# Int32 quantised values without a zero point in an adaptive-norm FFN kernel, with a reordered range of the product's inputs

**Profile.** How to read it: one execution, slowest core, us unless ns; L and a number is a source line. 1 busy time by engine, 2 the same in 40 slices (tenths; PEclk the granted TensorE clock), 3 DMA queues, 4 the chain that set the end, 5 groups by cost and what they waited for, 6 DMA issues and landing times.

```text
span 1125.6 us, 14382 instructions
## 1 busy us (share of the span) xinstructions
PE 886.9 (79%) x5467; PEld 487.0 (43%) x5467; DVE 823.3 (73%) x978; ACT 547.2 (49%) x474; POOL 67.5 (6%) x75
## 2 busy tenths in 40 slices
PE   7869998699999999987999998000000499999998
PEld 7668887544444444443444443000000244444443
DVE  3596999789787788598777789897799445555553
ACT  1103332362333333476877876598796423333330
POOL 2514421000000000000000000000000000000000
PEclk9969999899999999998999999555555699999999
DMA  9787688004332242457688685769983133333331
GB/s 341 270 244 233 183 248 235 1 2 176 132 140 102 102 168 93 168 186 278 260 326 320 263 325 220 273 241 424 424 358 117 61 112 116 117 118 116 118 118 47
DMA packets 64681, 218.79 MB, mean 194 GB/s; under 512 B 4800, under 2 KB 20544, under 8 KB 50560
## 3 DMA queue, kind: packets, MB, share of 16 engines
q1 hardware_dynamic: 64640, 218.26, 53.4%
HBM read 119.54 MB, written 98.70 MB: 194 GB/s over the span
## 4 chain that ended last, share of the span: by engine, by line
PE 67%; issue 16%; DVE 12%; ACT 3%; DMA 1%; SPq 0%; POOL 0%; DVEq 0%; ACTq 0%; POOLq 0%
PE bank L1603 31%; PE bank L1664 20%; PE bank L1529 5%; PE bank L1616 3%; PE bank L1450 2%; PE bank L1620 1%; PE bank L1500 1%; DVE sb_st_hi L994 1%; DVE sb_st_lo L995 1%; PE bank L1485 1%; DVE sb_arena L877 1%; DMA sb_arena<-in_x_turned 1%; ACT sb_arena L1291 1%; DVE sb_arena L1031 1%; DVE sb_st_hi L893 1%
## 5 line engine op out<-in xcount | busy, mean ns | idle before, releaser
L1603 PE MATMUL bank<-sb_arena 128*128 128x512 f16 x1920 | 420.0, 380 | 4.6 <-ACT sb_arena L1266 4.2
L1603 PEld LDWEIGHTS bank<-sb_arena 128*128 (+1 forms) x1920 | 187.2, 98 | 227.8 <-ACT sb_arena L1266 5.2
L1664 PE MATMUL bank<-sb_wd_region,sb_arena 128*128 128x512 f16 x1056 | 229.9, 381 | 0.0
L1664 PEld LDWEIGHTS bank<-sb_wd_region,sb_arena 128*128 128x128 f16 x1056 | 103.9, 98 | 125.7 <-issue 2.4
L1652 PE MATMUL bank<-sb_dgS,sb_ones 128*128 128x128 f32 x8 | 3.2, 498 | 186.3 <-DVEq L1125 186.3
L1249 ACT ACTIVATE sb_arena<-bank,sb_gS 128x512 f32<-128x512 f32 x88 | 60.5, 687 | 151.3 <-PE bank L1603 130.0
L994 DVE TENSOR_REDUCE sb_st_hi<-sb_arena 128x1 f32<-128x2048 f32 x44 | 100.2, 2278 | 2.2 <-ACT sb_arena L1249 2.2
L995 DVE TENSOR_REDUCE sb_st_lo<-sb_arena 128x1 f32<-128x2048 f32 x44 | 100.2, 2276 | 0.0
L1529 PE MATMUL bank<-sb_wd_region,sb_arena 128*128 128x128 f16 x1536 | 94.7, 223 | 0.0
L1529 PEld LDWEIGHTS bank<-sb_wd_region,sb_arena 128*128 128x128 f16 x1536 | 92.3, 100 | 4.2 <-issue 0.6
L1385 ACT ACTIVATE sb_arena<-sb_arena 128x2816 f16<-128x2816 f32 x16 | 40.8, 2550 | 87.9 <-DVE sb_arena L1103 87.9
(11 more groups left out here) (172 smaller groups left out, 1038.9 us busy)
## 6 DMA issues: line engine op xcount, KB each, us to landing
gate_raw<-sb_arena SPq DMA_DIRECT2D x11, 2048.0 KB, 6.3
sb_arena<-gate_raw SPq DMA_DIRECT2D x22, 1024.0 KB, 7.4
gated_raw<-sb_arena SPq DMA_DIRECT2D x20, 1024.0 KB, 4.1
sb_arena<-gated_raw SPq DMA_DIRECT2D x20, 1024.0 KB, 8.9
up_raw<-sb_arena SPq DMA_DIRECT2D x9, 2048.0 KB, 9.2
sb_arena<-up_raw SPq DMA_DIRECT2D x18, 1024.0 KB, 10.7
product_raw<-sb_arena SPq DMA_DIRECT2D x10, 1024.0 KB, 8.8
sb_arena<-product_raw SPq DMA_DIRECT2D x16, 640.0 KB, 6.1
```

The source lines that it names most:

```text
L1603: last = T.matmul(dst, lhs, rhs_of(xh * KT + k), start=(n == 0), stop=(n == 3 * KT - 1))
L1664: last = T.matmul(bank[s * DT + t][:, :], hd[:, s, o_:o_ + P], wdT[:, m, wh], start=(n == 0), stop=(n == 3 * MT - 1))
```

**Starting point.**

- time, median of 3 runs: 1128.05 us (1127.26 to 1130.71)
- the profiled execution: its own time / its span: 1127.38 / 1125.6 us
- PE busy: 886.9 us (79%)
- DVE busy: 823.3 us (73%)
- ACT busy: 547.2 us (49%)
- idle of PE before L1652 (row scales, ahead of the down projection): 186.3 us
- chain that ended last, by engine: PE 67%, issue 16%, DVE 12%, ACT 3%
- DMA over the span: 218.79 MB, mean 194 GB/s

**Reference program.**

```python
def block_qdq_weight(w, block=32, bits=4): ...      # 4-bit weights, one scale per 32

def act_qdq(x, bits=16):
    qmax = 2 ** bits - 1
    mn = jnp.minimum(jnp.min(x), 0.0)               # over the whole tensor
    mx = jnp.maximum(jnp.max(x), 0.0)
    scale = jnp.maximum((mx - mn) / qmax, 1e-12)
    zp = jnp.clip(jnp.round(-mn / scale), 0, qmax)
    q = jnp.clip(jnp.round(x / scale) + zp, 0, qmax)
    return (q - zp) * scale

xq = act_qdq(x)                                     # x: the convolution's output
up = act_qdq(einsum('bsh,ih->bsi', xq, wu))         # inner size 1376
gate = act_qdq(einsum('bsh,ih->bsi', xq, wg))
sig = fixed_qdq(sigmoid(gate), 1 / 65536)
gate = act_qdq(gate * sig)
o = act_qdq(gate * up)
return einsum('bsi,hi->bsh', o, wd)
```

**Change tried.** Every quantised tensor is now made in one ScalarE pass, `x / scale` written as int32, with no zero point; the scale's inverse is lowered where needed so that the range's ends stay inside. The two factors have two int32 buffers each. The sigmoid's quantisation moves from ScalarE to VectorE for all tiles. The gated range (S) is sent to GpSimd ahead of up's (U) and is finished first. The last range pass of up is split into 1,536 and 512 columns. The high part of a down chunk releases its matmuls before the low part is there, and the diagonal of the row scales is made early. The convolution's output is written already in the order of the projection's rows.

```diff
-            def known_range(which, n, k=None, negated=()):
+            def range_begin(which, n):
...
+            def range_end(which, k=None, negated=()):
...
+                ch(V.tensor_scalar(recip, ends, SMALL, None, ALU.max))
...
+                ch(V.reciprocal(recip, recip))
...
-                ch.then(V.tensor_scalar(par(which, ZP), r[:, 1:2], par(which, INV), MAGIC, ALU.mult, ALU.add))
-                ch.then(V.tensor_scalar(par(which, ZP), par(which, ZP), MAGIC, None, ALU.subtract))
+                ch.then(V.tensor_scalar(zero_point, r[:, 1:2], par(which, INV), None, ALU.mult))
+                ch(V.tensor_scalar(limit[:, 0:1], zero_point, -1.0, QMAX + 0.5, ALU.mult, ALU.add))
+                ch(V.tensor_scalar(limit[:, 1:2], zero_point, 0.5, None, ALU.add))
...
+                ch.then(V.scalar_tensor_tensor(limit, limit, BELOW, recip, ALU.mult, ALU.mult))
+                ch.then(V.tensor_scalar(par(which, INV), par(which, INV), limit[:, 0:1], limit[:, 1:2], ALU.min, ALU.min))
...
                 dve.wait_ge(xq_q, c + 1)
-                V.tensor_scalar(hi, by_row(xq[:, s]), par(X, ZP), VDN, ALU.subtract, ALU.mult).then_inc(xq_hi, 1)
...
-                V.tensor_scalar(xv[:, s], xq[:, s], par(X, ZP), VDN, ALU.subtract, ALU.mult).then_inc(xq_v, 1)
+                V.tensor_scalar(hi, xi[:, s], VDN, None, ALU.mult).then_inc(xq_hi, 1)
                 dve.wait_ge(xq_hi, c + 1)
-                V.tensor_tensor(lo, by_row(xv[:, s]), hi, ALU.subtract).then_inc(xq_lo, 1)
+                V.scalar_tensor_tensor(lo, xi[:, s], VDN, hi, ALU.mult, ALU.subtract).then_inc(xq_lo, 1)
...
-                V.tensor_scalar(nv[:, half], gq, -1.0, par(G, ZP), ALU.mult, ALU.add).then_inc(s_nv, 1)
...
-                if quantise:
-                    dve.wait_ge(s_sig, n + 1)
-                    V.tensor_scalar(sq, sig, SIG_ONE, None, ALU.mult).then_inc(s_sq, 1)
+                dve.wait_ge(s_sig, n + 1)
+                V.tensor_scalar(sq, sig, SIG_ONE, None, ALU.mult).then_inc(s_sq, 1)
...
-            raw_range(MT - 1, 1, ubuf, 1, u_ev, u_rd)
-            dve.wait_ge(u_rd, 2 + MT)
-            known_range(U, 2 * MT, negated=((NZP, ZP),))
-            dve.sem_inc(s_par, 1)
             dve.wait_ge(s_pr, 2 * MT)
...
-            known_range(S, 0, k=vm[:, 3:4], negated=((NINV, INV),))
+            range_begin(S, 0)
+            last_from = (CHUNKS - 1) * NC
+            for col, lo, hi in ((2 * MT - 1, HALF, last_from), (2 * MT, last_from, TOK)):
+                dve.wait_ge(u_ev, (MT - 1) * CHUNKS + hi // NC + 4)
+                ch(V.tensor_reduce(st_hi[:, col:col + 1], ubuf[:, 1, lo:hi], AX.X, ALU.max))
+                ch(V.tensor_reduce(st_lo[:, col:col + 1], ubuf[:, 1, lo:hi], AX.X, ALU.min))
+            range_begin(U, 2 * MT + 1)
+            range_end(S, k=vm[:, 3:4], negated=((NINV, INV),))
+            dve.sem_inc(s_par, 1)
+            range_end(U)
             dve.sem_inc(s_par, 1)
 
             def product(k, half, dst):
                 n = k * 2 + half
-                dve.wait_ge(s_q2g, n + 1)
-                dve.wait_ge(s_po, n + 2)
-                V.tensor_scalar(vg, qg[:, half], par(S, ZP), None, ALU.subtract).then_inc(s_vg2, 1)
-                settle_wait(dve, (s_vg2, n + 1), (s_vu2, n + 1))
-                V.tensor_tensor_reduce(dst, vg, vu[half], 1.0, st2[:, 1:2], ALU.mult, ALU.max,
+                settle_wait(dve, (s_q2g, n + 1), (s_q2u, n + 1))
+                V.tensor_tensor_reduce(dst, vg[:, half], vu[:, half], 1.0, st2[:, 1:2], ALU.mult, ALU.max,
                                        st2[:, 1:2]).then_inc(s_po, 1)
...
-                V.tensor_scalar(vd, qd, par(O, ZP), VDN, ALU.subtract, ALU.mult).then_inc(s_dv, 1)
...
-                V.tensor_tensor(hd[:, s, CH:2 * CH], vd, hd[:, s, 0:CH], ALU.subtract).then_inc(s_dlo, 1)
+                V.scalar_tensor_tensor(hd[:, s, CH:2 * CH], vd, VDN, hd[:, s, 0:CH], ALU.mult, ALU.subtract)\
+                    .then_inc(s_dlo, 1)
...
-            for t in range(KT):
-                ch.then(V.tensor_scalar(dgS[:, :], ident, dS[:, t:t + 1], None, ALU.mult))
-                dve.sem_inc(s_dg, 1)
-                dve.wait_ge(s_row, t + 1)
+            dve.wait_ge(s_row, KT)
...
+            def gate_factor(half, gate):
+                A.activation(vg[:, half], gate, ACT.Copy, scale=par(S, NINV)).then_inc(s_q2g, 1)
+
+            def up_factor(half, up):
+                A.activation(vu[:, half], up, ACT.Copy, scale=par(U, INV)).then_inc(s_q2u, 1)
+
             def factors(k, half, gate, up):
-                n = k * 2 + half
-                settle_wait(act, (s_po, n + 1))
-                A.activation(qu[:, half], up, ACT.Identity, bias=par(U, ZP), scale=par(U, INV)).then_inc(s_q2u, 1)
...
-                A.activation(qg[:, half], gate, ACT.Identity, bias=par(S, ZP), scale=par(S, NINV)).then_inc(s_q2g, 1)
-                settle_wait(act, (s_q2u, n + 1))
-                A.activation(vu[half], qu[:, half], ACT.Identity, bias=par(U, NZP)).then_inc(s_vu2, 1)
+                settle_wait(act, (s_po, k * 2 + half + 1))
+                up_factor(half, up)
+                gate_factor(half, gate)
...
             def down(c, s):
-                pe.wait_ge(s_dlo, c + 1)
+                pe.wait_ge(s_dhi, c + 1)
...
                     for m in range(MT):
-                        for vh, wh in ((0, 0), (0, 1), (1, 0)):
...
+                        for wh in range(2):
+                            T.matmul(dst, hd[:, s, m * DC + t * P:m * DC + (t + 1) * P], wdT[:, m, wh],
+                                     start=(m == 0 and wh == 0), stop=False)
+                    pe.wait_ge(s_dlo, c + 1)
```

More of the change, by code:

```diff
@@ L47 @@
 NB = H // BLK
-MAGIC = 1.5 * 2.0 ** 23
+SMALL = 1e-30
+BELOW = 1.0 - 2.0 ** -21
 QMAX = 65535.0
@@ L316, in build @@
         prod = kept[:, 0].rearrange("p (a b) -> p a b", a=2)
[L317 to L321, removed]
+        vg = at(O_A + 32 * KB, [2, HALF], I32)
+        vu = at(O_A + 48 * KB, [2, HALF], I32)
         o = O_A
@@ L358, in build @@
         bank = [ctx.enter_context(nc.psum_tensor(f"bank{i}", [P, 512], F32)) for i in range(8)]
-        X, G, U, S, O = range(5)
-        SC, INV, ZP, NSC, NINV, NZP = 0, 1, 2, 3, 4, 12
+        X, G, S, U, O = range(5)
+        SC, INV, ZP, NSC, NINV = range(5)
         def par(which, col):
@@ L653, in _ @@
             for half in range(2):
-                sp.wait_ge(s_q2g, 1 + half)
+                sp.wait_ge(s_q2u, 1 + half)
                 load_factor(ud_v, 1, half, uin, s_pin)
@@ L946, in known_range @@
                 dve.sem_inc(s_st, 1)
+            def range_end(which, k=None, negated=()):
                 dve.wait_ge(s_red, which + 1)
-                r = rg[:, which, 5:7]
+                ends, r, limit, recip = red[:, which, :], rg[:, which, 5:7], rg[:, which, 12:14], rg[:, which, 14:16]
                 d, q, e, f, n_ = (rg[:, which, 7 + j:8 + j] for j in range(5))
-                ch.then(V.tensor_scalar(r, red[:, which, :], 0.0, 1.0 if k is None else k, ALU.max, ALU.mult))
+                zero_point = par(which, ZP).bitcast(I32)
+                ch(V.tensor_scalar(recip, ends, SMALL, None, ALU.max))
+                ch.then(V.tensor_scalar(r, ends, 0.0, 1.0 if k is None else k, ALU.max, ALU.mult))
+                ch(V.reciprocal(recip, recip))
                 ch.then(V.tensor_tensor(d, r[:, 0:1], r[:, 1:2], ALU.add))
@@ L961, in known_range @@
                 if k is not None:
-                    ch.then(V.tensor_scalar(par(which, INV), par(which, INV), k, None, ALU.mult))
+                    ch(V.tensor_scalar(par(which, INV), par(which, INV), k, None, ALU.mult))
+                ch.settle()
+                ch.then(V.scalar_tensor_tensor(limit, limit, BELOW, recip, ALU.mult, ALU.mult))
+                ch.then(V.tensor_scalar(par(which, INV), par(which, INV), limit[:, 0:1], limit[:, 1:2], ALU.min, ALU.min))
                 for dst, src in negated:
@@ L964, in known_range @@
                     ch.then(V.tensor_scalar(par(which, dst), par(which, src), -1.0, None, ALU.mult))
-            known_range(X, STEPS + 1)
-            ch.then(V.tensor_scalar(gS[:, :], gS[:, :], par(X, SC), 1.0 / (WUP * VDN), ALU.mult, ALU.mult))
+            range_begin(X, STEPS + 1)
+            range_end(X)
             dve.sem_inc(s_par, 1)
+            V.tensor_scalar(gS[:, :], gS[:, :], par(X, SC), 1.0 / (WUP * VDN), ALU.mult, ALU.mult).then_inc(s_gsc, 1)
             def x_halves(c, s):
-                cols = slice(c * NC, (c + 1) * NC)
-                hi, lo = (xT[:, KT * h:KT * (h + 1), cols].rearrange("p r (q o) -> p q r o", o=CHAN) for h in range(2))
-                by_row = lambda v: v.rearrange("p (q r o) -> p q r o", r=KT, o=CHAN)
+                hi, lo = (xT[:, KT * h:KT * (h + 1), c * NC:(c + 1) * NC] for h in range(2))
@@ L1015, in _, with gated @@
             dve.wait_ge(g_rd, MT)
-            known_range(G, 2 * MT, negated=((NSC, SC),))
+            range_begin(G, 2 * MT)
```

(97 more changed lines are left out.)

91 lines of the change are left out of this document (30 added, 61 removed).

**After the run.** Run time went down by 2.9%.

| | before | after |
|---|---|---|
| time, median | 1127.99 us (4 runs) | 1095.13 us (1094.44 to 1096.83, 4 runs) |
| ratio | | 0.9707, 95% interval 0.9687 to 0.9726 |
| span of the profiled execution | 1125.6 us | 1095.0 us |
| PE / DVE / ACT busy | 886.9 / 823.3 / 547.2 us | 884.9 / 759.9 / 467.9 us |

What follows compares the result with a forecast made beforehand. The stretch without TensorE work, from up's last evacuation to the first down matmul, was taken to bound the kernel. Savings of 12 + 18 + 9 - 1 + 2 = 40 us gave 1088 us, range 1077 to 1102.

Steps and rivals of the forecast that it cites:

- The passes of the product stage: Between first and last product pass: engines at 4.8 us per half instead of 6.2, only first three and last four tiles gain, 18 us.
- The start of the down projection: First quantised chunk to first down matmul: zero-point conversion, low part and row scales leave the path, 9 us off.
- The head of the stretch: Up's last evacuation to first product pass: shorter range passes, no conversions, one range computation overlapping ScalarE, 12 us off.
- The up projection: In the up projection, some of TensorE's small waits go, 2 us off.
- The longer range arithmetic: Ahead of the down projection, longer range arithmetic gives back 1 us of the gain.
- The down projection, predicted unchanged: Down projection to the end: starts earlier but is no shorter, so the time follows one for one.
- The strongest way to a slower kernel: Product stage: int32 halves ScalarE's speed, 22 halves cost 44 us more, about 1145 us; chance of slower 0.03.

**Why the prediction was right in sum and wrong in one term.**

The kernel went from 1128 to 1095 us (ratio 0.9707, 0.9687 to 0.9726). The forecast was 1088 us, a fall of 40. The main cause of the gain is the stretch between the two projections, in which TensorE has no work: there one ScalarE pass of 2.0 us and one VectorE pass of 1.3 us per half tile fell away, which counts outside the part that is bound by bytes. That took the body of this stretch, from the first product pass to the last, from 142.0 to 123.8 us. With such passes put back as dummies, alone, the kernel took 1118.7 us, 23.6 us more: 19.9 in the body and 3.4 ahead of the first product, where the old kernel had hidden a pass and the dummies don't. The second cause is the start of the down projection, 15.3 us before and 5.5 after: with its old order put back alone the kernel took 1103.45 us, 8.3 us more. These two parts make 28 of the 30.6 us between the two profiled executions. The range of the forecast, 1077 to 1102 us, was wide enough to hold a term of 12 us that did not come; that the total lies in it says nothing for this term.

**The passes of the product stage: 18 us predicted, 18.2 us in the traces.** The prediction said that the engines alone could go at 4.8 us per half instead of 6.2, but that the middle tiles stay at 15 us each, as 6.3 MB at more than 410 GB/s take that long. The timeline of the kernel after shows the product pass of one half of three tiles:

```profile
755.35 2.35 DVE L1068 CUSTOM_DVE_ANT_0 sb_arena<-sb_arena,sb_st 128x2048 f32<-128x2048 int32 x1 [4.21 <-DMA product_raw<-sb_arena]
...
770.51 2.35 DVE L1068 CUSTOM_DVE_ANT_0 sb_arena<-sb_arena,sb_st 128x2048 f32<-128x2048 int32 x1 [5.19 <-DMA product_raw<-sb_arena]
...
785.33 2.35 DVE L1068 CUSTOM_DVE_ANT_0 sb_arena<-sb_arena,sb_st 128x2048 f32<-128x2048 int32 x1 [4.84 <-DMA product_raw<-sb_arena]
```

15.2 and 14.8 us per tile, where 6.3 MB at the 426 GB/s of this stretch are 14.8 us; before, the same half of three tiles started at 765.93, 780.82 and 795.66 us, 14.9 and 14.8 us. Engines that were 1.3 us faster per half changed nothing there, the time went into waits. Two runs show what the limit is. With a second buffer for the products the wait for stores turned into a wait for loads and the kernel took 1093.4 us, within the interval of the kernel with one. With half of each factor's bytes not loaded it took 1080.2 us (one run), and the body fell from 123.8 to 109.8 us. So in these tiles it is bytes at about 426 GB/s, and the store named as the releaser is only the transfer that happened to be last in the queue. The Trainium skill, HBM Reference, section "Specifications (TRN2)", gives about 425 GB/s for a core that streams alone, bounded by its 16 DMA engines; the 426 GB/s of this stretch agree.

**The start of the down projection: 9 us predicted, 9.8 us in the traces.** The low part (3.1 us), the row scales (4.7 us) and the zero-point pass (1.7 us) left the path. The run with the old order put back has 13.3 us there, 7.8 us for the first two, and 2.0 us remain for the third.

**The head of the stretch: 12 us predicted, 0.2 us measured. This is the step that failed.** The prediction said that from up's last evacuation to the first product pass two full range passes would shrink to two over 512 columns, that the conversion ahead of each gated half would go, and that one range computation would overlap ScalarE. It counted 18 us for this stretch, up to the start of the zero-point pass at 723.35 us; the product itself started at 725.38 us, 20.0 us behind the evacuation. The shorter passes come to some 3.4 us and the overlapped computation to 3, which leaves more than 5 us to the conversions; the one conversion next to this stretch, at 700.93 us, was over before the evacuation ended. So that part could only come by an earlier VectorE, and the split too needs VectorE to be ready for the first 1,536 columns before the last 512 arrive. It was not, neither before nor after. The kernel before, in which the evacuation ended at 705.41 us:

```profile
710.21 2.28 DVE L994 TENSOR_REDUCE sb_st_hi<-sb_arena 128x1 f32<-128x2048 f32 x1
```

The kernel after, VectorE in the timeline:

```profile
704.11 2.35 DVE L1029 CUSTOM_DVE_ANT_0 sb_arena<-sb_arena,sb_st 128x2048 f32<-128x2048 int32 x1 [0.19 <-DVE sb_arena L1027]
...
706.89 1.75 DVE L1056 TENSOR_REDUCE sb_st_hi<-sb_arena 128x1 f32<-128x1536 f32 x1 [0.17 <-DVE sb_vm L1050]
708.56 1.74 DVE L1057 TENSOR_REDUCE sb_st_lo<-sb_arena 128x1 f32<-128x1536 f32 x1
710.22 0.68 DVE L1056 TENSOR_REDUCE sb_st_hi<-sb_arena 128x1 f32<-128x512 f32 x1
710.82 0.68 DVE L1057 TENSOR_REDUCE sb_st_lo<-sb_arena 128x1 f32<-128x512 f32 x1
```

The last evacuation ended at 701.4 us, and VectorE began its range passes at 706.9, with all columns waiting: 5.5 us behind the evacuation, where it had been 4.8 us behind. Four passes then end 4.6 us later, which two full ones of 2.3 us also would. The overlapped range computation did save 3 us, but 1.7 us went back: the first product now waits for two ScalarE gate passes and one up pass, 6.0 us from the gated range to the product instead of 4.3. Together that is the 0.2 us. Of the 9.4 us by which the profiled execution missed the forecast fall of 40, this stretch makes 11.8; the other terms gave 2.4 us more than they were put at. With the old order of the ranges put back alone the kernel took 1094.7 us (1093.1 to 1098.6), not told apart from 1095.1: what this part of the edit gives here is too small to see. As VectorE comes last in both kernels, the line between this stretch and the up projection matters little: for both together 14 us were forecast, and the first product started 4.2 us earlier.

Why VectorE is late is partly shown. The conversion did go (1.3 us per half), but the int32 values now share memory with the gated values, so ScalarE waits until a store has landed before it can quantise. The kernel after:

```profile
682.06 2.00 ACT L1276 ACTIVATE sb_arena<-sb_arena,sb_rg 128x2048 int32<-128x2048 f32 x1 [6.60 <-DMA gated_raw<-sb_arena]
...
686.56 1.23 DVE L1027 TENSOR_SCALAR sb_arena<-sb_arena 128x2048 uint16<-128x2048 f32 x1 [4.80 <-ACT sb_arena L1282]
```

With buffers of their own for the last five halves VectorE finished 2.8 us earlier, the stretch from the last evacuation to the first product was 16.8 us instead of 19.8, and the kernel took 1093.7 us, not told apart from 1095.1. So the shared memory accounts for some 3 us; why VectorE is late by the rest stays open.

**The small terms.** The up projection was to give 2 us. Both projections gave 5.6: from TensorE's first projection matmul to up's last evacuation it was 485.2 us before (220.17 to 705.41) and 479.6 after (221.72 to 701.36), and 479.2 to 479.9 us in the traces of all six variants of the kernel after. The total of 4.0 us up to the evacuation is smaller because the projections began 1.6 us later, and that start scatters, from 221.2 to 226.0 us in the variants. TensorE's idle time ahead of the projections' matmuls fell from 4.6 to 0.4 us. Another 2.9 us lie in the last evacuation, which ended 3.7 us behind the last matmul before and 0.8 us after. Before, ScalarE had stood still there for VectorE's zero-point conversion (L1031):

```profile
702.25 2.00 ACT L1291 ACTIVATE sb_arena<-sb_arena,sb_rg 128x2048 f32<-128x2048 f32 x1 [2.99 <-DVE sb_arena L1031]
704.16 1.25 ACT L1266 ACTIVATE sb_arena<-bank,sb_uS 128x512 f32<-128x512 f32 x2
```

Against this, one of TensorE's waits for VectorE, at 518 us, grew from 5.8 to 6.9 us. The longer range arithmetic cost 0.6 us where 1 was said. The down projection, predicted unchanged, took 1.0 us more. A table of the kernel after by stretches (us, PE, PEld, DVE, ACT and POOL busy, granted clock, DMA share, GB/s) shows where it began:

```profile
859.00:864.00 5.00, 4.65 (x11) 1.60 (x12) 3.09 (x1) 1.74 (x3) 0.00 (x0) 0.50 0.15 50
864.00:869.00 5.00, 5.00 (x22) 2.21 (x21) 0.87 (x1) 3.85 (x2) 0.00 (x0) 0.89 0.00 0
```

Its first 11 matmuls, up to 864 us, ran at a granted clock of 0.50, the 1.2 GHz level, after TensorE had had no work since 701 us. Before, the four row-scale steps ran at that clock ahead of them. That this is the whole 1.0 us was not tried, and the down projection took from 234.2 to 235.7 us in the variants and the kernel after, with 234.7 before, so the 1.0 us may be scatter.

The strongest way to a slower kernel, int32 passes on ScalarE at half speed, did not come about: they took 2.00 us for 2,048 columns where uint16 had taken 2.09. (The uint16 pass also added the zero point as a bias, so the 0.09 us need not come from the type.)

**What to carry to other kernels.**

Passes that fall away count only in the stretches that the engines bound: divide the bytes of each stretch by the rate that the trace reaches there, and give the faster engines no credit where that is the longer time. Before a last pass is split so that less of it stands behind the last input, look whether its engine is idle when that input comes; here it was 5 us behind, already in the trace of the kernel before, and the split and the reordering gave nothing that the runs can show. Work ahead of a stage that needs only constants, or only the high part of a value, is cheap to take off the path: at one stage start that gave 8 us.

**What the runs showed of the hardware.**

Writing or reading int32 instead of uint16 or float32 cost nothing. ScalarE took 2.00 us for 128x2048 float32 to int32, and 2.00 us for float32 to float32 in the kernel before. VectorE took 2.35 us for the product of two int32 sources, as for float32, and 1.23 us for a pass over one source of int32 to float32, in the run with the passes put back. The Trainium skill, VectorE: DVE Perf Modes, section "What auto-detection actually checks", lets an operation with a single source and its destination in SBUF run at double rate, if their outermost dimensions are both even or equal, and gives no double rate to two sources of 32 bits; the 1.23 against 2.35 us agree.

A store of 1 MB took 10.4 us from issue to landing in the kernel after, 6.9 us with half of each factor's bytes not loaded and 19.7 us with two product buffers, all medians of the same stage. With one and with two buffers the queues moved the same 426 GB/s from 755 to 800 us: with the queues full the landing time tells the length of the queue.
